# MLP blocks in four 64 by 64 tiles of TensorE's array, and inputs and outputs laid out by tile

### What is the reference?

```python
# x: (4, 32, 32, 192) float32; w: (2, 8, 24, 24); b: (2, 8, 24)
xk = jnp.fft.rfft2(x, axes=(1, 2), norm='ortho')      # 32 x 17 positions, 192 channels
xr, xi = real and imaginary part, as (B, H, 17, 8 blocks, 24)
o1r = relu(xr @ w1[0] - xi @ w1[1] + b1[0])           # per block
o1i = relu(xi @ w1[0] + xr @ w1[1] + b1[1])
o2r = softshrink(o1r @ w2[0] - o1i @ w2[1] + b2[0], 0.01)
o2i = softshrink(o1i @ w2[0] + o1r @ w2[1] + b2[1], 0.01)
out = jnp.fft.irfft2(o2r + 1j * o2i, s=(32, 32), axes=(1, 2), norm='ortho') + x
```

### Which lines change?

The MLP products go to four tiles of 64 by 64 of the array. A slot's two blocks now lie at partitions 0 to 48 and 64 to 112, each with its own row of ones and 48 rows; `quadrants` takes two slots at once and does, for each half of the positions, four matmuls of 49 rows and 64 columns, all in float32. The split of MLP1B into high and low parts is gone (`oh`, `ol`, `wh`, `wl`), with its VectorE instructions. MLP stages swap the blocks' halves on the way, so the weights are laid out accordingly. The input comes laid out by tile (4 KB rows per partition, one or two transfers per tile), the output goes out by batch and half in transfers of several KB per partition; copies into slots are cut by block instead of by slot. The odd products of FWD come before the even ones; for tiles 0 and 1 the last butterfly of the even part is done in TensorE (twice the matmuls) instead of on VectorE. Three matmuls of zeros run ahead of the first product. The transposes are over 113 rows instead of 96, and ORDER is changed.

```diff
-ORDER = [("DFT8", 0), ("DFT8", 1), ("LOAD", 2), ("FWD", 0), ("FWD", 1), ("DFT8", 2), ("FWD", 2), ("DFT8", 3),
-         ("LOAD", 3), ("MLP1A", 0), ("MLP1B", 0), ("MLP1A", 1), ("HERMITE", 0), ("MLP1B", 1), ("HERMITE", 1),
-         ("FWD", 3), ("DFT8", 4), ("MLP2A", 0), ("DFT8", 5), ("MLP2A", 1), ("LOAD", 4), ("FWD", 4), ("MLP2B", 0),
-         ("MLP1A", 2), ("MLP1B", 2), ("FWD", 5), ("HERMITE", 2), ("TRANS", 0), ("MLP2B", 1), ("MLP1A", 3),
-         ("MLP1B", 3), ("MLP2A", 2), ("TRANS", 1), ("HERMITE", 3), ("MLP2B", 2), ("INVE", 0), ("MLP2A", 3),
-         ("MLP2B", 3), ("INVO", 0), ("TRANS", 2), ("INVE", 1), ("INVO", 1), ("TRANS", 3), ("INVE", 2), ("INVO", 2),
+ORDER = [("LOAD", 2), ("LOAD", 3), ("DFT8", 0), ("DFT8", 1), ("DFT8", 2), ("LOAD", 4), ("FWD", 0), ("FWD", 1),
+         ("DFT8", 3), ("FWD", 2), ("FWD", 3), ("MLP1A", 0), ("DFT8", 4), ("DFT8", 5), ("MLP1B", 0), ("FWD", 4),
+         ("HERMITE", 0), ("MLP1A", 1), ("MLP1B", 1), ("MLP1A", 2), ("HERMITE", 1), ("MLP2A", 0), ("MLP1B", 2),
+         ("MLP2B", 0), ("FWD", 5), ("MLP2A", 1), ("MLP2B", 1), ("TRANS", 0), ("HERMITE", 2), ("MLP1A", 3),
+         ("MLP1B", 3), ("INVE", 0), ("HERMITE", 3), ("TRANS", 1), ("MLP2A", 2), ("MLP2B", 2), ("INVE", 1),
+         ("MLP2A", 3), ("MLP2B", 3), ("INVO", 0), ("TRANS", 2), ("INVO", 1), ("TRANS", 3), ("INVE", 2), ("INVO", 2),
          ("INVE", 3), ("INVO", 3)]
...
 def pieces(t):
     at = t * P
     while at < (t + 1) * P:
-        n = min(SC - at % SC, (t + 1) * P - at)
-        yield at // C, at % C // SC, at - t * P, at % SC, n
+        n = min(BLK - at % BLK, (t + 1) * P - at)
+        blk = at % C // BLK
+        yield at // C, blk // 2, at - t * P, QUAD_P * (blk % 2) + 1 + 2 * (at % BLK), n
         at += n
...
+            def load_x(t):
+                sp.dma_start(xs[t], x[t]).then_inc(in_x[t], 32)
...
+                for b, s, row, to, n in pieces(t):
+                    sp.dma_start(xm[b][to:to + 2 * n, s, :],
                                  xp[t % 3][row:row + n].rearrange("p r n -> p (r n)")).then_inc(xm_in[b, s, t], 16)
...
+                    if b < B - 1 or i == 0:
+                        sp.wait_ge(out_ready, 2 * HI * b + 2 * i + 2)
+                        sp.dma_start(out[b, :, i], ob[b % 2][:, i]).then_inc(stored[b], 16)
+                    else:
+                        sp.wait_ge(out_ready, 2 * HI * b + 2 * i + 1)
+                        sp.dma_start(out[b, :, i, 0:2], ob[b % 2][:, i, 0:2]).then_inc(stored[b], 16)
+            def load_w(k):
+                sp.dma_start(wt[:, k], w_slots[:, k]).then_inc(in_w[k], 16)
+            sp.dma_start(xs[0][:, 0], x[0, :, 0]).then_inc(in_x[0], 16)
+            sp.dma_start(k_fwde[:], c_fwde.rearrange("n p f -> p n f")).then_inc(in_kf[0], 16)
+            sp.dma_start(xs[1][:, 0], x[1, :, 0]).then_inc(in_x[1], 16)
+            load_w(0)
+            sp.dma_start(k_sign[:], c_sign).then_inc(in_sign, 16)
...
+                    if t == 0 and i == 1:
+                        pe.wait_ge(fwdn_ready, 2)
                     for p in range(2):
-                        if i == 0:
+                        if i == 1 and t < F_LONG:
                             to = o[:, p, 0:2 * EVEN].rearrange("q (r n) -> q r n", r=2)
                             for k, (at, n) in enumerate(F_CLASSES[p]):
-                                w = p * F_EVEN + 2 * at
+                                table = k_fwde[:, p, 2 * at:2 * (at + n)]
+                                for j in range(2):
+                                    rhs = k_fwdn[:, p, :] if j == 1 and k == 1 else table
+                                    last = nc.tensor.matmul(to[:, :, at:at + n], yb[t % 2][:, p, j, :], rhs,
+                                                            start=j == 0, stop=j == 1)
+                        elif i == 1:
+                            to = o[:, p, 0:2 * EVEN].rearrange("q (r n) -> q r n", r=2)
+                            for k, (at, n) in enumerate(F_CLASSES[p]):
                                 last = nc.tensor.matmul(to[:, :, at:at + n], ye[t % 2][:, p, k, :],
-                                                        k_fwd[:, w:w + 2 * n], start=True, stop=True)
+                                                        k_fwde[:, p, 2 * at:2 * (at + n)], start=True, stop=True)
                         else:
                             for k in range(2):
-                                at = 2 * F_EVEN + (2 * p + k) * 2 * ODD
                                 last = nc.tensor.matmul(o[:, p, 0:2 * ODD], yo[t % 2][:, p, k, :],
-                                                        k_fwd[:, at:at + 2 * ODD], start=k == 0, stop=k == 1)
+                                                        k_fwdo[:, 2 * p + k], start=k == 0, stop=k == 1)
                     last.then_inc(fwd_mm, 1)
-            def product(o, lhsT, rhs, m):
-                for k in range(2):
-                    last = nc.tensor.matmul(o[0:m, k, 0:HALF], lhsT, rhs[:, k * HALF:(k + 1) * HALF],
-                                            start=True, stop=True)
+            def quadrants(st, b, i, k, rhs):
...
+                o = [claim(st, b, i + a) for a in range(2)]
+                for h in range(2):
+                    for j in range(2):
+                        for a in range(2):
+                            rows = slice(QUAD_P * a, QUAD_P * a + K_B)
+                            to = QUAD_P * (j ^ a)
+                            last = nc.tensor.matmul(o[a][to:to + QUAD_P, h, 0:HALF], wt[rows, k, i + (j ^ a), :],
+                                                    rhs(i + (j ^ a))[rows, h * HALF:(h + 1) * HALF],
+                                                    start=True, stop=True)
                 return last
             def mlp1a(b):
                 if b == 0:
-                    pe.wait_ge(neg_done, 6)
-                    pe.wait_ge(ones_done, NX)
-                for s in range(SLOTS):
-                    for t in range(F_TILES):
-                        if (b, s, t) in xm_in:
-                            pe.wait_ge(xm_in[b, s, t], 16)
-                    o = claim("MLP1A", b, s)
-                    product(o, wt[:, 0, s, :], xm[b][:, s, :], ONE + 1).then_inc(m1a_mm, 1)
+                    pe.wait_ge(w_done[0], 1)
+                for i in range(0, SLOTS, 2):
+                    for s in (i, i + 1):
+                        for t in range(F_TILES):
+                            if (b, s, t) in xm_in:
+                                pe.wait_ge(xm_in[b, s, t], 16 * parts[b, s, t])
+                    quadrants("MLP1A", b, i, 0, lambda s: xm[b][:, s, :]).then_inc(m1a_mm, 2)
             def mlp1b(b):
                 if b == 0:
-                    pe.wait_ge(wl_ready, 1)
-                for s in range(SLOTS):
-                    pe.wait_ge(ol_ready, SLOTS * b + s + 1)
-                    o = claim("MLP1B", b, s)
-                    for k in range(2):
-                        for n, (w, h) in enumerate(((wh, oh), (wh, ol), (wl, oh))):
-                            last = nc.tensor.matmul(o[0:ROWS_X, k, 0:HALF], w[:, s, :],
-                                                    h[s][:, k * HALF:(k + 1) * HALF], start=n == 0, stop=n == 2)
-                    last.then_inc(m1b_mm, 1)
+                    pe.wait_ge(w_done[1], 2)
+                for i in range(0, SLOTS, 2):
+                    pe.wait_ge(o1_ready, SLOTS * b + i + 2)
+                    quadrants("MLP1B", b, i, 1, lambda s: o1[s]).then_inc(m1b_mm, 2)
...
-                    last = nc.tensor.matmul(to[0:rows, s * ROWS_X:(s + 1) * ROWS_X], xm[b][0:ROWS_X, s, at],
+                    last = nc.tensor.matmul(to[0:rows, s * P:s * P + ROWS_X], xm[b][0:ROWS_X, s, at],
...
+            pe.wait_ge(zero_done, 1)
+            zero = zs[1][:].rearrange("p h r t c -> p (h r t c)")
+            for _ in range(WARM):
+                nc.tensor.matmul(ps[:, (2 * NPAIR - 1) * BANK:], zero[:, 0:P], zero[:, 0:BANK], start=True, stop=True)
...
+                    o = pair("MLP1A", b, s)[:, :, 0:HALF]
+                    nc.scalar.activation(o1[s][:].rearrange("p (k n) -> p k n", k=2), o, ACT.Relu).then_inc(o1_ready, 1)
...
+            act.dma_start(xs[0][:, 1], x[0, :, 1]).then_inc(in_x[0], 16)
+            act.dma_start(k_fwdo[:], c_fwdo.rearrange("n p f -> p n f")).then_inc(in_kf[1], 16)
+            act.dma_start(xs[1][:, 1], x[1, :, 1]).then_inc(in_x[1], 16)
+            act.dma_start(xs[2], x[2]).then_inc(in_x[2], 32)
...
+                dve.wait_ge(y_own, t + 1 + max(0, t - F_LONG))
                 nc.vector.tensor_tensor(yo[t % 2][:], ya[:, :, 0:2], ya[:, :, 2:4], ALU.subtract).then_inc(y_odd, 1)
-            def mlp1a(b):
-                for s in range(SLOTS):
-                    dve.wait_ge(oh_ready, SLOTS * b + s + 1)
-                    if b:
-                        dve.wait_ge(m1b_mm, SLOTS * (b - 1) + s + 1)
-                    nc.vector.scalar_tensor_tensor(
```

(164 more changed lines are left out.)

137 lines of the change are left out of this document (54 added, 83 removed).

### What did one profiled run look like?

One profiled execution on the slowest core, in us unless ns is written; L12 is line 12 of the kernel. 1 busy time (PEld: TensorE's weight loads), 2 busy tenths in 40 slices (PEclk: granted clock), 3 DMA queues, 4 the chain that ended last, 5 costly groups with the idle time before them and its releaser, 6 DMA issues.

```text
span 123.3 us, 1902 instructions
## 1 busy us (share of the span) xinstructions
PE 102.2 (83%) x608; PEld 85.2 (69%) x608; DVE 90.0 (73%) x161; ACT 65.6 (53%) x109; POOL 58.7 (48%) x48
## 2 busy tenths in 40 slices
PE   0007499999996999999999999999999999999200
PEld 0006489879795777877998779786777989899100
DVE  0075829998889799858879698884766579699930
ACT  0000612577784567577859979789568392913000
POOL 8960069921954920049396396932955910000000
PEclk9999999999999999999999999999999999999985
DMA  2978965486500077043003300000000015444574
GB/s 72 267 217 214 269 188 134 103 236 175 150 0 5 3 192 259 21 99 88 0 0 91 90 0 0 8 0 0 0 0 5 0 45 152 125 130 120 139 195 125
DMA packets 12140, 12.07 MB, mean 98 GB/s; under 512 B 1665, under 2 KB 9985, under 8 KB 12130
## 3 DMA queue, kind: packets, MB, share of 16 engines
q1 hardware_dynamic: 11122, 11.07, 33.3%
q10 hardware_dynamic: 1008, 0.89, 2.5%
HBM read 5.46 MB, written 3.15 MB: 70 GB/s over the span
## 4 chain that ended last, share of the span: by engine, by line
PE 75%; DVE 7%; SPq 6%; DMA 4%; issue 2%; ACT 1%; DVEq 0%
PE ps L287 36%; PE ps L281 10%; PE ps L312 7%; PE ps L376 7%; PE ps L331 5%; PE ps L276 5%; DMA k_fwd<-c_fwd 4%; SPq L217 4%; PE ps L363 4%; SPq L236 2%; DVE xs L603 2%; DVE xs L604 1%; DVE od L598 1%; PE ps L366 1%; DVE xm L558 1%
## 5 line engine op out<-in xcount | busy, mean ns | idle before, releaser
L648 POOL TENSOR_TENSOR xm<-y,xm 96x544 f32<-96x544 f32 x16 | 21.3, 1358 | 20.5 <-DVE y L573 20.5
L287 PE MATMUL ps<-xm,wt 97*97 97x272 f32 x128 | 30.6, 393 | 0.0
L287 PEld LDWEIGHTS ps<-xm,wt 97*97 97x97 f32 x128 | 20.8, 164 | 8.1 <-issue 0.4
L640 POOL TENSOR_TENSOR xm<-y,xm 96x544 f32<-96x544 f32 x16 | 21.0, 1341 | 10.8 <-DVE y L533 10.8
L276 PE MATMUL ps<-k_fwd,ye 128*128 128x160 f32 (+1 forms) x48 | 9.1, 344 | 10.9 <-DVE ye L508 9.9
L276 PEld LDWEIGHTS ps<-k_fwd,ye 128*128 128x128 f32 x48 | 8.6, 238 | 11.5 <-issue 11.1
L573 DVE SCALAR_TENSOR_TENSOR y<-ps,up 96x544 f32<-96x544 f32 x16 | 11.2, 717 | 7.3 <-ACT up L439 7.3
L287 PE MATMUL ps<-o,wt 97*96 97x272 f32 x64 | 15.3, 392 | 0.0
L281 PE MATMUL ps<-k_fwd,yo 128*128 128x256 f32 x48 | 13.6, 433 | 1.7 <-DMA k_fwd<-c_fwd 1.7
L399 ACT ACTIVATE xp<-ps 128x576 f32<-128x576 f32 (+1 forms) x12 | 7.5, 624 | 11.5 <-PE ps L281 9.2
L287 PEld LDWEIGHTS ps<-o,wt 97*96 97x96 f32 x64 | 10.3, 163 | 3.9
(11 more groups left out here) (44 smaller groups left out, 159.0 us busy)
## 6 DMA issues: line engine op xcount, KB each, us to landing
out<-xs SPq DMA_DIRECT2D x30, 96.0 KB, 2.2
xs<-x SPq DMA_DIRECT2D x28, 96.0 KB, 3.0
xm<-xp SPq DMA_DIRECT2D x12, 204.0 KB, 3.2
wt<-w_slots SPq DMA_DIRECT2D x1, 582.0 KB
xm<-xp SPq DMA_DIRECT2D x4, 136.0 KB, 2.8
k_fwd<-c_fwd SPq DMA_DIRECT2D x1, 512.0 KB, 5.0
k_invo<-c_invo SPq DMA_DIRECT2D x1, 512.0 KB, 4.3
xs<-x ACTq DMA_DIRECT2D x4, 96.0 KB, 2.7
```

What stands on the lines that cost most here:

```text
L287: last = nc.tensor.matmul(o[0:m, k, 0:HALF], lhsT, rhs[:, k * HALF:(k + 1) * HALF], start=True, stop=True)
L640: nc.gpsimd.tensor_tensor(xx, y0[s][:], xx, ALU.add).then_inc(x1_p, 1)
L648: nc.gpsimd.tensor_tensor(zz, y1[s][:], zz, ALU.add).then_inc(z_p, 1)
```

### How fast was the old version?

| what | value |
|---|---|
| time, median of 3 runs (lowest to highest) | 125.06 us (124.61 to 125.41) |
| time of the profiled execution | 125.1 us |
| its span in the profile | 123.3 us |
| TensorE matmuls busy (PE) | 102.2 us, 83% of the span |
| TensorE weight loads busy (PEld) | 85.2 us, 69% |
| VectorE busy (DVE) | 90.0 us, 73% |
| ScalarE busy (ACT) | 65.6 us, 53% |
| GpSimd busy (POOL) | 58.7 us, 48% |
| chain of waits that ended last | PE 75%, DVE 7%, SPq 6%, DMA 4% |
| DMA | 12140 packets, 12.07 MB, mean 98 GB/s |
| mean granted clock of TensorE | 0.983 |

### Faster or slower?

Faster: a run takes 11.8% less time than it did.

The changed kernel takes 111.66 us (median of 4 runs, 109.9 to 114.45) against 125.23 us for the kernel before (median of 4, 124.61 to 126.26). The ratio is 0.8816, with a 95% interval of 0.8685 to 0.8947. The ratios in this document leave disturbed runs out; the medians are over all runs.

The account below looks back on a forecast made before the run. TensorE was taken to bound the middle of the kernel, mostly by MLP products. The terms 26.7 + 4 - 3 = 27.7 us, less about 12 us of new waits, gave 125 - 16 = 109 us, range 102 to 119 us.

Parts of the forecast that it names:

- Quarters run together: MLP products on TensorE: all four array quarters overlap as the inverse transform's halves do, so a stage takes half its time.
- The rival, overlap in twos and 127 us: MLP products: quarters overlap only in twos, a stage stays at 3.67 us, about 127 us in all; chance of slower 0.08.
- A stage in 1.84 us instead of 3.67, 26.7 us of TensorE work removed: MLP stages on TensorE: 16 stages take 29.4 us instead of 56.1 us, removing 26.7 us.
- VectorE relieved by 11.5 us: MLP1B's split on VectorE goes: 90.0 to 78.5 us of work, off the chain today but needed once TensorE is short.
- The start worth 4 us: Start of the kernel: quicker first odd products and inputs arriving in fewer, larger transfers save an estimated 4 us.
- Longer even products and wider transposes costing 3 us: Costs set against the gain: 2 us of longer even products in tiles 0 and 1, 1 us of wider transposes.
- 12 us lost to new waits: Middle of the kernel: VectorE and ScalarE alternate with TensorE slot by slot, losing about 12 us of the paper gain.
- the case against it: Quarters overlap only in twos, three-pass stages lose 2.6 us, many small slot transfers: about 127 us; chance of slower 0.08.
- the last matmul: End of the kernel: the last matmul stands at 110.21 us, and the 13 us chain behind it hardly changes.

Follow-up runs that it names:

- the first profile after the change: The changed kernel itself, profiled in its first timing against the kernel before: profiled execution 111.1 us, span 109.2 us; median of those runs 111.66 us.
- the second profile: The changed kernel run again with nothing changed, timed beside other variants: profiled span 107.4 us; median 109.77 us, 0.884 of the kernel before.

### Why was the prediction right, and where it was not?

The prediction was faster, 109 us in a range of 102 to 119; measured were 111.66 us, and 109.77 us when repeated. The main cause of the gain is that the four 64 by 64 quarters of the array run together. With everything of the change kept but the MLP products put back on the whole array, in full float32, the kernel took 126.33 us against 109.77 us with the quarters and 124.0 us for the kernel before, all in one batch of runs. That variant also loads 0.5 MB more of weights and starts its MLP 2.0 us later; the other 15.0 us of the 17.0 us between the profiled spans lie behind that point.

The sum came out near the mark partly by luck, as its misses offset each other. The profiled span fell by 14.1 us, from 123.3 to 109.2 us: 2.6 us ahead of the first MLP product, 10.3 us in the middle, 1.2 us behind the point where the chain of waits leaves TensorE.

- **Quarters run together: right.** It was inferred from two matmuls of different row halves that start 10 ns apart in the inverse transform. In the changed kernel four passes start within 70 ns, and 16 passes run in four rounds. The rival, overlap in twos and 127 us, fell.
- **A stage in 1.84 us instead of 3.67, 26.7 us of TensorE work removed: right only where nothing waits.** In a variant that loaded the tables of the inverse transform later, so that its first MLP stage was not held up, the 32 passes ran in 2.19 us as the profile counts them, and a pass's modelled length of 0.39 us is the tail of that, so they started over 1.80 us. But in the changed kernel most pairs of slots are separate bursts: four rounds of 0.229 us and a tail of 0.23 us, 1.15 to 1.18 us each. The MLP occupied TensorE for 36.4 us in the first profile after the change and for 35.0 us in the second, not 29.4. Before it was 56.1 us by the pieces of the chain, or 58.9 us with the tails that overlap other products, so some 20 to 24 us went, not 26.7: this term was the one sized too large.
- **VectorE relieved by 11.5 us: right in size, its worth not shown.** VectorE's busy time went from 90.0 to 77.8 us. The variant on the whole array had the same relief (77.7 us) and was not faster than the kernel before, though it also carried 2.6 us more of MLP1B work and the later start.
- **The start worth 4 us: sized too small, and in part given back.** The first products begin at 7.5 us instead of 9.9 us and run at full speed: eight odd ones take 1.99 us instead of 3.78. The forward products of the first three tiles end at 17.7 us instead of 24.3 us, 6.6 us earlier. But the first MLP product starts only 2.6 us earlier (21.6 instead of 24.2 us): one tile more of forward products (2.7 us) was moved ahead of it, and it waits 1.02 us for slot copies.
- **Longer even products and wider transposes costing 3 us: right in size.** The even products of tiles 0 and 1 take 1.98 us each instead of 0.99, and the transposes cost 1.94 us a batch instead of 1.65.
- **12 us lost to new waits: near in size, but the prediction named only a part of them.** Between the first MLP product and the point where the chain leaves TensorE, its busy time fell by 20.8 us and its idle time rose from 1.0 to 11.5 us. The prediction gave ScalarE and VectorE as the reason. They are there: a burst of 1.18 us alternates with evacuations of 0.62 to 0.74 us, and on the chain ScalarE went from 1% to 17% and VectorE from 7% to 13%, as TensorE went from 75% to 37%. But SyncE's queue went from 6% to 18%, and to 31% in the second profile, the faster one. There the issues of 26 of the 36 slot copies, about 0.8 us each, stand on the chain from 14.5 to 35.4 us, behind tables whose issue keeps SyncE until about 14.5 us. The prediction had these many small transfers only in the case against it. The Trainium skill, "TensorEngine Tiling (Array Packing)", PSUM Bottleneck, warns that after a fourfold speedup of TensorE the PSUM copy may become the bottleneck; at a gain of up to twofold the trace agrees in part, in the shares of ScalarE and VectorE above. No run took the evacuations or the copies away, so how the 10.5 us divide between them stays open. With half of the columns of every MLP product left out, the kernel took 115.51 us, but it ran at half clock for long stretches (mean 0.839), so it doesn't decide this either.
- **Not foreseen: the clock.** No term of the sum held it. The prediction treated a shorter busy time on TensorE as free; in fact idle time can take the clock. In one profiled execution TensorE waited 1.02 and 1.45 us between 20.6 and 24.2 us and then fell to half clock, and 32 passes took 3.77 us; that cost about 1.6 us of its 109.2 us span. In another (107.4 us) it waited 0.12 and 1.54 us and kept its clock, and the variant on the whole array waited 2.19 us there and kept it too, so the length of one wait doesn't tell.
- **One reading was wrong:** it called 110.21 us the last matmul. The chain leaves TensorE there, but the last batch's odd inverse products run from 111.95 us on. The stretch behind it, 13.1 us and taken as unchanged, became 11.9 us in the first profile after the change (97.3 to 109.2 us).

### What carries over to other kernels?

Where a matmul uses at most 64 rows and 64 columns, look in the trace for matmuls on different parts of the array that start together; if they do, blocks on the diagonal can go to quarters and cost half. Then read what evacuates PSUM and what brings the operands, since the gain stops there, and keep the bursts long: several pairs of slots back to back give the full factor of two. One pair between waits took 1.15 us against 2.07 us on the whole array, and against 1.84 us where the whole array ran on without a gap, a factor of 1.8 or 1.6. Taking still more work off TensorE, once it waits, can make the kernel slower through its clock, so judge such a step by the granted clock of its stretches and not by busy time.

### What did the runs show of the hardware that was not expected?

- The clock fell without any long idle time. With half of the MLP products left out it first fell behind a wait of 3.36 us (0.50 from 27 to 33 us). But it was back at 1.00 from 34 to 40 us, where TensorE worked in bursts of 0.69 us, busy for 2.01 and 1.36 us of 3 us each and never idle for more than 1.3 us, and then it fell again: 0.54 in the next 3 us. The Trainium skill, "TensorE: Matmul & The Clock Gate", A second HAM failure mode, tells of a kernel whose frequent short idle times between groups of matmuls made the clock oscillate; this case's run agrees. By estimate the slower products added some 9 us to the chain, as much as the shorter MLP bursts took off it.
- The two passes of a quarter's float32 product do not hold up the other quarters: the first four records of a burst start within 70 ns, and the next four only a pass of 0.23 us later, so that 16 passes take four rounds (1.15 us).
- Issuing one 256 KB table took SyncE 6.26 us (issue at 6.74 us) in the changed kernel while the inputs were still arriving, and 0.69 us (at 27.6 us) in the variant that loaded it later.
